# Second feed-forward product: four code parts in place of three and one scaled part, and another cut of ScalarE's loop

**Trace summary.** The page is one execution under the profiler, slowest core; times in us unless marked ns, Lnnn a source line. Parts: engine busy times, 40 slices in busy tenths (PEclk is TensorE's granted clock), DMA queues, the critical chain, the costliest instruction groups (busy, mean ns, idle before and its releaser), DMA issues.

```text
span 1991.6 us, 34066 instructions
## 1 busy us (share of the span) xinstructions
PE 1876.8 (94%) x9081; PEld 1541.2 (77%) x9081; DVE 1617.9 (81%) x2359; ACT 1425.1 (72%) x2952; POOL 1206.3 (61%) x1019
## 2 busy tenths in 40 slices
PE   7779998989898989989999999999999999999998
PEld 7667787778787868877788878878878788788876
DVE  5478887878787878866889888988888888888887
ACT  5277676667575757656787778777877787778775
POOL 2034443434343434446797779777977788788776
PEclk9889999999999999989999999999999999999999
DMA  7423343333333334238301100110011011101100
GB/s 272 146 55 97 113 118 107 112 112 112 111 114 107 116 109 112 87 129 321 114 14 43 43 23 21 43 43 19 24 43 43 1 43 43 43 0 42 43 22 22
DMA packets 140351, 158.48 MB, mean 80 GB/s; under 512 B 72929, under 2 KB 85473, under 8 KB 138161
## 3 DMA queue, kind: packets, MB, share of 16 engines
q1 hardware_dynamic: 140208, 157.07, 25.0%
HBM read 96.61 MB, written 60.42 MB: 79 GB/s over the span
## 4 chain that ended last, share of the span: by engine, by line
PE 72%; DVE 11%; issue 6%; ACT 6%; POOL 1%; ACTq 0%; DVEq 0%; POOLq 0%
PE score L1672 11%; PE score L1675 10%; PE work L1049 8%; PE work L1687 8%; PE work L1004 6%; PE work L1085 6%; PE tbank L1702 5%; PE tbank L1705 5%; PE work L1705 3%; PE tbank L1071 3%; PE work L1702 3%; DVE y L1576 2%; ACT prob L756 2%; DVE total L901 2%; DVE pT L866 2%
## 5 line engine op out<-in xcount | busy, mean ns | idle before, releaser
L1576 DVE SCALAR_TENSOR_TENSOR y<-score,s_col,y 128x512 f32<-128x512 f32 x768 | 575.6, 750 | 136.3 <-ACT y L1490 95.7
L1443 POOL TENSOR_TENSOR z_sum<-z_sum,z_part 128x512 f32<-128x512 f32 x320 | 411.3, 1300 | 46.3 <-ACT z_part L1507 44.5
L1431 POOL TENSOR_TENSOR a<-y,a 128x512 fp32r<-128x512 f32 x256 | 331.6, 1295 | 170.6 <-ACT y L1499 152.9
L1672 PE MATMUL score<-hT,w 128*128 128x512 f32 x1024 | 404.6, 395 | 2.5 <-issue 0.5
L1675 PE MATMUL score<-hT,w 128*128 128x512 f32 x1024 | 399.5, 390 | 0.0
L645 POOL TENSOR_TENSOR prob<-prob,inv 128x1232 f32<-128x1232 f32 x64 | 144.1, 2251 | 392.4 <-DVE inv L903 392.4
L1507 ACT ACTIVATE z_part<-tbank,s_col 128x512 f32<-128x512 f32 x320 | 209.8, 687 | 117.1 <-PE tbank L1705 108.5
L756 ACT ACTIVATE prob<-prob,neg_peak 128x77 f32<-128x77 f32 x1024 | 275.0, 356 | 2.2 <-DVE neg_peak L895 2.2
L1672 PEld LDWEIGHTS score<-hT,w 128*128 128x128 f32 x1024 | 192.1, 188 | 64.8 <-DVE y L1576 14.7
L1687 PE MATMUL work<-a,w 128*128 128x512 f32 x768 | 218.9, 393 | 5.0 <-POOL a L1431 4.9
L1675 PEld LDWEIGHTS score<-hT,w 128*128 128x128 f32 x1024 | 192.3, 188 | 37.4
(11 more groups left out here) (113 smaller groups left out, 3386.9 us busy)
## 6 DMA issues: line engine op xcount, KB each, us to landing
x_sb<-in_x SPq DMA_DIRECT2D x16, 1024.0 KB, 6.3
res<-in_x SPq DMA_DIRECT2D x64, 256.0 KB, 3.4
w_kept_dram<-made SPq DMA_DIRECT2D x16, 1024.0 KB, 5.1
x_kept_dram<-res SPq DMA_DIRECT2D x64, 256.0 KB, 2.0
x<-x_kept_dram SPq DMA_DIRECT2D x16, 1024.0 KB, 5.2
out_x<-x SPq DMA_DIRECT2D x64, 256.0 KB, 2.4
w<-w_kept_dram SPq DMA_DIRECT2D x16, 576.0 KB, 11.7
codes<-in_fc_q SPq DMA_DIRECT2D x32, 256.0 KB, 5.4
```

Of the source, the lines that this page charges most:

```text
L1431: nc.gpsimd.tensor_tensor(a[:, f % 2, LO, :], y[:, f % 2, :], a[:, f % 2, HI, :].bitcast(F32), ALU.subtract).then_inc(a_lo, 1)
L1443: nc.gpsimd.tensor_tensor(z_sum[:, c + 1, :], z_sum[:, c + 1, :], z_part[part_of(f, c)][:, :], ALU.add).then_inc(z_added, 1)
L1576: nc.vector.scalar_tensor_tensor(out=y[:, f % 2, :], in0=g_bank[:, k, :], scalar=s1_col[:, k, f:f + 1], in1=y[:, f % 2, :], op0=ALU.mult, ...
L1672: nc.tensor.matmul(g_bank[:, k, :], w[f][:, hi], hT[par][:, HI, k, :], start=True, stop=False)
```

**Timings so far.**

| what | value |
|---|---|
| median time | 1989.01 us (three runs) |
| time of the profiled execution | 1993.69 us |
| its span | 1991.6 us |
| PE busy | 1876.8 us, 94% of the span |
| DVE busy | 1617.9 us, 81% |
| ACT busy | 1425.1 us, 72% |
| POOL busy | 1206.3 us, 61% |
| a `z_sum` addition on POOL (L1443) | 320 of 1300 ns |
| a `z_part` scaling on ACT (L1507) | 320 of 687 ns |
| PE in the chain that ended last | 72% of the span |

**Reference program.**

```python
def _dequant(q, scales, g):                      # g = 128
    K, N = q.shape
    w = (q.astype(jnp.float32) - 128.0).reshape(K // g, g, N) * scales[:, None, :]
    return w.reshape(K, N)

x = x + xattn(layernorm(x), ctx, ctx, mask, ...)
h = layernorm(x) * gamma + beta                  # 16 x 512 rows, 512 columns
y = silu(h @ _dequant(fc1_q, fc1_scales, 128) + fc1_bias)      # 512 -> 2048
z = y @ _dequant(fc2_q, fc2_scales, 128) + fc2_bias            # 2048 -> 512
x = x + 0.5 * z
```

**Change tried.** The scaled part goes: its weights, its buffers, its preparation, its bank's role and `take_s` on ScalarE. All four column parts are codes, `z_sum[:, c]` for part `c`. `route` now gives VectorE parts 0 and 1 in every step, part 2 in steps 6, 9, 11, 12 and 15, and part 3 in step 15; the rest goes by ScalarE and GpSimd, with four buffers in place of three. For each sequence that is 38 VectorE operations on `z_sum` (27 before) and 24 GpSimd additions (20 before). In the attention stage the issue of the code loads and the stores of the prepared weights moves from SyncE's queue to ScalarE's. ScalarE's feed-forward loop over pairs of sequences, whose edge was at the end of a sequence, now has it at step 7; before, `run` had `with eng.Fori(1, BATCH // 2 - 1) as pair: body(pair * 2, 0); body(pair * 2 + 1, 1)`.

```diff
-NS = 3
-DW = DM - NS * P
+NS = 4
-W2_HI, W2_LO = slice(CODES, CODES + DW), slice(CODES + DW, CODES + 2 * DW)
-W_FIRST = slice(0, CODES + 2 * DW)
+CODE_LO = slice(CODES, 2 * CODES)
-PARTS = 3
+PARTS = 4
+BY_VECTOR = (6, 9, 11, 12)
 def route(f, c):
-    if c == 0 or f == NF - 1 or (c == 1 and f not in (1, 2, 3, 4, 5, 13)):
+    if c < 2 or f == NF - 1 or (c == 2 and f in BY_VECTOR):
         return "vector"
     return "side" if f else "set"
...
@@ on_sync, attention
-            keep_made(b - 1)
-            load_codes(b)
...
@@ on_gpsimd, attention (float_scaled and scale_codes go too)
-            lo_scaled(b - 1)
...
@@ on_scalar, attention
+                elif g == 1:
+                    keep_made(b - 1)
+                    load_codes(b)
+                    a_his(b, par, g - 1)
...
-                if g == 3:
-                    hi_scaled(b)
...
-    g_bank, s_bank, z_bank = attn.score, attn.work[0], [attn.work[1]] + attn.tbank
+    g_bank, z_bank = attn.score, attn.work + attn.tbank
...
-    TURN_H = {11: 2, 12: 1, 13: 2, 14: 2}
+    TURN_H = {11: 2, 12: 1, 13: 1, 14: 1}
+    TURN = 7
...
@@ on_scalar, feed_forward
-        run(act, start, body, end)
+        early, late = range(TURN), range(TURN, NF)
+        start()
+        blocks(0, 0, early)
+        blocks(0, 0, late)
+        blocks(1, 1, early)
+        with act.Fori(1, BATCH // 2) as pair:
+            blocks(pair * 2 - 1, 1, late)
+            blocks(pair * 2, 0, early)
+            blocks(pair * 2, 0, late)
+            blocks(pair * 2 + 1, 1, early)
+        blocks(LAST, 1, late)
+        end()
...
@@ on_tensor, feed_forward
             for f in range(NF):
                 fc1(b, par, f, lo)
                 turns(b, f, 0)
-                fc2_scaled(*back(b, f, 2))
-                turns(b, f, 1)
-                fc2_codes(*back(b, f, 2), 0, lo)
-                turns(b, f, 2)
-                fc2_codes(*back(b, f, 2), 1, lo)
-                turns(b, f, 3)
-                fc2_codes(*back(b, f, 2), 2, lo)
-                turns(b, f, 4)
+                for c in range(NS):
+                    fc2_codes(*back(b, f, 2), c, lo)
+                    turns(b, f, c + 1)
```

More of the change, by code:

```diff
@@ L43 @@
 NF = FF // P
-NS = 3
-DW = DM - NS * P
+NS = 4
 CODES = NS * P + DM
 CODE_HI = slice(0, CODES)
-W2_HI, W2_LO = slice(CODES, CODES + DW), slice(CODES + DW, CODES + 2 * DW)
-W_FIRST = slice(0, CODES + 2 * DW)
-CODE_LO = slice(CODES + 2 * DW, 2 * CODES + 2 * DW)
-W_ROW = 2 * CODES + 2 * DW
-PARTS = 3
+CODE_LO = slice(CODES, 2 * CODES)
+W_ROW = 2 * CODES
+PARTS = 4
+BY_VECTOR = (6, 9, 11, 12)
 def route(f, c):
-    if c == 0 or f == NF - 1 or (c == 1 and f not in (1, 2, 3, 4, 5, 13)):
+    if c < 2 or f == NF - 1 or (c == 2 and f in BY_VECTOR):
         return "vector"
@@ L473, in attention @@
     aT = sb("aT", [P, 2, 2, KT, SEQ], F32R)
[L474 to L477, removed]
+    q1, q2 = ff_weights
+    codes = sb("codes", [P, CODES], I32)
     made = sb("made", [P, W_ROW], F32R)
@@ L505, in attention @@
     code_f, code_hi, code_lo, lo_summed = (sem(n) for n in ("code_f", "code_hi", "code_lo", "lo_summed"))
-    s_raw, s_f, s_hi, s_lo = (sem(n) for n in ("s_raw", "s_f", "s_hi", "s_lo"))
     any_lo, all_lo, lo_turned = sem("any_lo"), sem("all_lo"), sem("lo_turned")
@@ L532, in load_x @@
                 head.load_x(sp, b)
[L534 to L551, removed]
         def load_mask(b, par):
@@ L625, in end @@
             ff_head.load_w(sp, UNDER - 1)
-            keep_made(LAST)
             for t in range(TT):
@@ L646, in norm @@
                                         ALU.mult).then_inc(normed, 1)
[L648 to L656, removed]
         def float_codes(f):
-            nc.gpsimd.tensor_scalar(made[:, CODE_LO].bitcast(F32), codes[:, DW:DW + CODES], -ZERO_POINT, None,
+            nc.gpsimd.tensor_scalar(made[:, CODE_LO].bitcast(F32), codes[:, :], -ZERO_POINT, None,
                                     ALU.add).then_inc(code_f, 1)
@@ L668, in lo_codes @@
                                     made[:, CODE_HI].bitcast(F32), ALU.subtract).then_inc(code_lo, 1)
[L670 to L675, removed]
         def codes_ready(f):
             if exists(f):
-                pool.wait_ge(codes_in, f * 48 + 48)
+                pool.wait_ge(codes_in, f * 32 + 32)
                 wait(pool, made_kept, f * 16)
@@ L706, in body @@
             gather_lo(b - 1, 1 - par)
-            float_scaled(b)
             add_bo(pool, b - 1, 2)
@@ L710, in body @@
             norm(b + 1, 0)
-            scale_codes(b)
             add_bo(pool, b - 1, 3)
@@ L716, in end @@
             ff_head.on_gpsimd(pool)
-            lo_scaled(LAST)
             gather_lo(LAST, 1)
@@ L759, in exps, with load_codes, keep_made @@
                     ins.then_inc(exp_done, 1)
+        def load_codes(f):
+            if exists(f):
+                nc.scalar.dma_start(codes[:, 0:DM], one(q2.rearrange("(f p) n -> f p n", p=P), f)
+                             .rearrange("o p n -> (o p) n")).then_inc(codes_in, 16)
+                nc.scalar.dma_start(codes[:, DM:2 * DM].rearrange("p (k n) -> p k n", n=P),
+                             one(q1.rearrange("(k p) (f n) -> f p k n", p=P, n=P), f)
+                             .rearrange("o p k n -> (o p) k n")).then_inc(codes_in, 16)
+        def keep_made(f):
+            if exists(f):
+                act.wait_ge(code_lo, f + 1)
+                act.wait_ge(lo_summed, f + 1)
+                nc.scalar.dma_start(one(w_dram, f).rearrange("o p n -> (o p) n").bitcast(F32),
+                             made[:, :].bitcast(F32)).then_inc(made_kept, 16)
         def hi_codes(f):
-            act.wait_ge(codes_in, f * 48 + 48)
+            act.wait_ge(codes_in, f * 32 + 32)
             wait(act, made_kept, f * 16)
-            nc.scalar.activation(made[:, CODE_HI], codes[:, DW:DW + CODES], ACT.Identity,
+            nc.scalar.activation(made[:, CODE_HI], codes[:, :], ACT.Identity,
                                  bias=minus_zero[:, 0:1]).then_inc(code_hi, 1)
-        def hi_scaled(f):
-            act.wait_ge(s_f, f + 1)
-            nc.scalar.activation(made[:, W2_HI], scaled[:, :], ACT.Copy).then_inc(s_hi, 1)
         def sum_lo(f, par):
@@ L777, in sum_lo @@
                 wait(act, any_lo, f)
-                nc.scalar.activation(codes[:, DW:DW + CODES].bitcast(F32), made[:, CODE_LO].bitcast(F32), ACT.Abs,
+                nc.scalar.activation(codes[:, :].bitcast(F32), made[:, CODE_LO].bitcast(F32), ACT.Abs,
                                      accum_out=lo_sum[:, par:par + 1]).then_inc(lo_summed, 1)
@@ L838, in end @@
             sum_lo(LAST, 1)
+            keep_made(LAST)
         run(act, start, body, end)
@@ L1211, in load_w @@
     def load_w(sp, f):
-        sp.dma_start(w[f][:, W_FIRST].bitcast(F32), w_dram[f, :, W_FIRST].bitcast(F32)).then_inc(w_in[f], 16)
+        sp.dma_start(w[f][:, CODE_HI].bitcast(F32), w_dram[f, :, CODE_HI].bitcast(F32)).then_inc(w_in[f], 16)
     def load_w_lo(sp, f):
@@ L1333, in feed_forward @@
         sem(n) for n in ("g_full", "y_begun", "added", "a_hi3", "silu_done", "a_lo3"))
-    s_full, s_taken, z_full, out_ready = sem("s_full"), sem("s_taken"), sem("z_full"), sem("out_ready")
+    z_full, out_ready = sem("z_full"), sem("out_ready")
     z_scaled, z_added, z_summed, z_turned = (sem(n) for n in ("z_scaled", "z_added", "z_summed", "z_turned"))
@@ L1442, in add_z @@
                         pool.wait_ge(z_added, tally(b, f - 1, c, ("side",)))
-                    nc.gpsimd.tensor_tensor(z_sum[:, c + 1, :], z_sum[:, c + 1, :], z_part[part_of(f, c)][:, :],
+                    nc.gpsimd.tensor_tensor(z_sum[:, c, :], z_sum[:, c, :], z_part[part_of(f, c)][:, :],
                                             ALU.add).then_inc(z_added, 1)
@@ L1510, in scale_z @@
                     act.wait_ge(z_full, (b * NF + f) * NS + (c + 1))
-                    wait(act, z_turned, (b - 1) * KT + (c + 2))
-                    nc.scalar.activation(z_sum[:, c + 1, :], z_bank[c][:, :], ACT.Identity,
-                                         scale=s2_col[:, c, f:f + 1], bias=b2_col[:, c + 1:c + 2]
+                    wait(act, z_turned, (b - 1) * KT + (c + 1))
+                    nc.scalar.activation(z_sum[:, c, :], z_bank[c][:, :], ACT.Identity,
+                                         scale=s2_col[:, c, f:f + 1], bias=b2_col[:, c:c + 1]
                                          ).then_inc(z_scaled, 1)
[L1516 to L1522, removed]
         def make_r(b, par, t):
@@ L1535, in start, with blocks @@
             act.wait_ge(halved, 2)
[L1536 to L1541, removed]
+        def blocks(b, par, fs):
+            for f in fs:
+                begin(b, f)
                 if f - 1 in NEXT_H:
@@ L1544, in body @@
                 activate(*back(b, f, 1))
-                if f == 1:
-                    take_s(b - 1)
                 for c in range(NS + 1):
@@ L1555, in body @@
                     make_r(b, par, RES[f])
```

(29 more changed lines are left out.)

**Forecast.** VectorE was to replace TensorE as the feed-forward limit: 66.7 us of work a sequence, about 67.2 with small waits, nearly the old period; attention added 0 us. Hence 1990 us, no change that matters, range 1975 to 2006.

**Outcome.** Slower: a run takes 1.0% more time than it did.

The changed kernel takes 2009.07 us (median of four runs, 2008.19 to 2009.91), the kernel before 1988.72 us beside it: a ratio of 1.0103, 95% interval 1.0085 to 1.012. The profiled execution of the kernel after took 2009.53 us, its span is 2007.7 us.

A forecast was written before the change was run, and what follows sets the result against it.

The forecast's parts named there:

- TensorE's saving of 0.227 us a step: Feed-forward stage: one matmul fewer in each of 16 steps, 0.227 us each, saves TensorE 3.6 us a sequence on the path.
- VectorE as the new limit at 66.7 us a sequence: Feed-forward stage: with 11 more operations VectorE needs 66.7 us a sequence against TensorE's 62.7, so VectorE becomes the limit.
- small waits should bring the period to about 67.2: Feed-forward stage: VectorE's 66.7 us plus small waits give about 67.2 us a sequence, nearly the old period.
- figure for TensorE alone, 62.7 us: Feed-forward stage: after losing one matmul a step, TensorE alone would need about 62.7 us a sequence, 58 us less in all.
- GpSimd falling behind by 1 us a sequence for 16 us: Feed-forward hand-overs with VectorE: one GpSimd wait of 1 us a sequence gives 2006 us; slower had chance 0.36 overall.
- ScalarE's loop edge hidden at step 7: Feed-forward loop edge of ScalarE: TensorE's idle 1.15 us fits a wait there, expected hidden at step 7, not counted again.
- Attention worth 0 us: Attention stage: a few small operations leave ScalarE and GpSimd, three DMA issues a sequence reach ScalarE; taken as 0 us.

**Why the prediction missed.**

The change takes 58 us of matmuls from TensorE and came out 20 us slower. Two things happened: the feed-forward stage got 52.7 us longer, for which VectorE's new work, in steps that were already full, is the largest single cause that the runs show (with it taken back alone the kernel took 1976.7 us in place of 2009.1), and the attention stage got 36.6 us shorter, which a mere shift of ScalarE's code gives as well. The forecast of 1990 us had neither; that it lies only 19 us off is luck, for the two errors cancel in part.

**TensorE's saving of 0.227 us a step: right, where nothing else is in a step.** Plain steps went from 3.85 to 3.63 us. Steps 0, 4, 6 and 15 of a sequence kept that saving, 0.85 us in all; steps with other work lost it and more.

**VectorE as the new limit at 66.7 us a sequence: its work was sized rightly, the period was not.** A sequence in the changed kernel runs from 1165.88 to 1235.77 us by VectorE's first output, 69.89 us; six waits of 0.5, 0.73, 0.63, 0.53, 0.47 and 0.17 us stand in it, so the work is 66.9 us. The step of the prediction that failed is "small waits should bring the period to about 67.2": it set the means of two engines over a whole sequence side by side and allowed 0.5 us for the rest. The period is 70.3 us. (Its figure for TensorE alone, 62.7 us, does not follow from its own rows either: 67.2 less 3.6 is 63.6. Little hangs on it, as VectorE's 66.7 is above both.) A reading of this is that VectorE's load is uneven, and that with one PSUM bank for each part the engines cannot run far ahead of each other, so that an engine's slack in one step hardly pays for another. It fits the stretch below; the banks were not varied.

The prediction overlooked something about the part that left. It gathered in one bank over all steps, so that TensorE did not wait for that bank to be emptied between steps, and it stood first in TensorE's second product; now a part whose bank VectorE must have emptied stands there. Waits of the second product's weight loads between 1068 and 1884 us (total us, times, longest us), the longest line of the kernel after and then the only line of the kernel before:

```profile
PEld work L1658 <- DVE z_sum L1557: 52.8, 155, 0.4
```

```profile
PEld work L1687 <- POOL a L1431: 5.3, 5, 1.2
```

With two smaller lines of this kind, 7.9 and 4.0 us, these loads waited 64.7 us for VectorE's `z_sum` operations, where before they waited for none. How much of the lost time this order costs by itself, apart from VectorE's load, no run shows.

VectorE's uneven load shows most clearly in steps 5 to 9, where it also makes the statistics of the next sequence. VectorE in the changed kernel over these steps, in order of time:

```profile
1177.48 2.33 DVE L1542 SCALAR_TENSOR_TENSOR y<-score,s_col,y 128x512 f32<-128x512 f32 x3
1179.73 1.40 DVE L1557 SCALAR_TENSOR_TENSOR z_sum<-work,s_col,z_sum 128x512 f32<-128x512 f32 x2
1181.04 1.28 DVE L1194 BATCH_NORM_STATS2 stats<-x 128x6 f32<-128x512 f32 x2
1182.24 2.31 DVE L1542 SCALAR_TENSOR_TENSOR y<-score,s_col,y 128x512 f32<-128x512 f32 x3
1184.46 1.40 DVE L1557 SCALAR_TENSOR_TENSOR z_sum<-work,s_col,z_sum 128x512 f32<-128x512 f32 x2
1185.78 0.68 DVE L1194 BATCH_NORM_STATS2 stats<-x 128x6 f32<-128x512 f32 x1
1186.38 2.31 DVE L1542 SCALAR_TENSOR_TENSOR y<-score,s_col,y 128x512 f32<-128x512 f32 x3
1188.61 1.40 DVE L1557 SCALAR_TENSOR_TENSOR z_sum<-work,s_col,z_sum 128x512 f32<-128x512 f32 x2
1189.92 0.68 DVE L1194 BATCH_NORM_STATS2 stats<-x 128x6 f32<-128x512 f32 x1
...
1191.00 2.29 DVE L1542 SCALAR_TENSOR_TENSOR y<-score,s_col,y 128x512 f32<-128x512 f32 x3
1193.20 1.40 DVE L1557 SCALAR_TENSOR_TENSOR z_sum<-work,s_col,z_sum 128x512 f32<-128x512 f32 x2
1194.52 0.74 DVE L1557 SCALAR_TENSOR_TENSOR z_sum<-tbank,s_col,z_sum 128x512 f32<-128x512 f32 x1
1195.18 2.31 DVE L1542 SCALAR_TENSOR_TENSOR y<-score,s_col,y 128x512 f32<-128x512 f32 x3
1197.41 1.40 DVE L1557 SCALAR_TENSOR_TENSOR z_sum<-work,s_col,z_sum 128x512 f32<-128x512 f32 x2
1199.54 2.32 DVE L1542 SCALAR_TENSOR_TENSOR y<-score,s_col,y 128x512 f32<-128x512 f32 x3 [0.73 <-ACT y L1460]
```

From 1177.48 to 1198.73 us (the last pair of `z_sum` operations begins at 1197.41 and they start 0.66 us apart) VectorE does 21.25 us of work without a gap; TensorE's five steps, counted from one step's first matmul to the next's, take 4.05, 3.66, 4.74, 4.25 and 4.81 us in the mean over the sequences, 21.51 in all. In the chain that ended last, VectorE takes over from TensorE in this stretch and gives back 9.5 us later (start, length, what):

```profile
1183.80 0.05 DVE y L1542
...
1193.34 0.50 PE score L1638
```

Between these two the chain has nothing but VectorE and its sequencer: there VectorE sets the time. With eleven of VectorE's `z_sum` operations cut, steps 5 and 7 to 9 gave back 1.36 us of the 1.84 that the whole sequence did. The same stretch in the kernel before, its beginning and its end:

```profile
1199.03 2.33 DVE L1576 SCALAR_TENSOR_TENSOR y<-score,s_col,y 128x512 f32<-128x512 f32 x3 [0.86 <-ACT y L1490]
1201.27 0.74 DVE L1591 SCALAR_TENSOR_TENSOR z_sum<-work,s_col,z_sum 128x512 f32<-128x512 f32 x1
1201.92 1.28 DVE L1225 BATCH_NORM_STATS2 stats<-x 128x6 f32<-128x512 f32 x2
...
1217.35 0.74 DVE L1591 SCALAR_TENSOR_TENSOR z_sum<-tbank,s_col,z_sum 128x512 f32<-128x512 f32 x1
1218.99 2.33 DVE L1576 SCALAR_TENSOR_TENSOR y<-score,s_col,y 128x512 f32<-128x512 f32 x3 [0.89 <-ACT y L1490]
```

There it was 18.98 us of work (1199.03 to 1218.01), which five steps of 3.85 us just cover; five steps of 3.63 us are 18.15 us. So even VectorE's old load is 0.8 us too long there for the pace of sixteen matmuls. That is worked out from the traces; no run spread the statistics over other steps.

**What is shown of the causes.** With eleven of VectorE's 38 `z_sum` operations cut to 8 of 512 columns, so that it had its old number of full ones, the changed kernel went from 2009.1 to 1976.7 us, 32 us and the largest single share. With ScalarE's row work (the layer norm's rows and the residual's) moved ahead of its scalings, out of the way of `y`, it took 1990.6 us, 18.5 us less, with nothing left out of the result. With ten of GpSimd's 24 additions cut it took 1999.5 us, 9.5 us less; that is what became of the way in which the prediction thought it could be slower, GpSimd falling behind by 1 us a sequence for 16 us: it is real, but smaller. With all three together it took 1953.5 us, and a sequence 67.1 us, the old period with a matmul less in each step. The feed-forward stage then lasts 1079.5 us, against 1080.5 in the kernel before: the three account for the 52.7 us that it got longer, and not for the 58 us that the matmuls that left should have saved. What holds that back is only partly known. One piece is seen: with all three relieved, the edge of ScalarE's loop at step 7 lies open, once in two sequences. From the chain that ended last in that kernel:

```profile
1231.73 0.68 ACT z_part L1479
1232.42 1.72 issue
1234.40 0.79 ACT y L1462
1235.21 0.76 DVE y L1544
```

ScalarE stands 1.72 us before `y`, for nothing that the profile shows, and VectorE waits 1.43 us for it. The rest, spread over steps 1 to 3, 7 to 9 and 11 to 14, stays open: VectorE's uneven load is a part of it by the sums above, and its rival, the hand-over through single PSUM banks, was not tried by itself. That rival is far from ruled out: in this kernel the second product's weight loads still wait 36.7 us for VectorE's `z_sum` operations between 1068 and 1884 us.

**ScalarE's loop edge hidden at step 7: right for this kernel**, in which VectorE waits 0.24 us at the turn at 1256.58 us. It is worth little: with the old loop put back alone the kernel took 2010.5 us, no difference clear of the spread, and its feed-forward stage was 3.0 us longer in the trace. But the gain was counted on top of a TensorE that sets the period, and that no longer held.

**Attention worth 0 us: wrong by 37 us.** In the kernel before, ScalarE stood idle for 7.5 to 8.3 us at each of the five turns of its attention loop (5.26 and 2.98 us in one of them), 40.6 us in all. With 20 idle instructions put ahead of that loop and nothing else changed, the kernel before fell from 1989.4 to 1952.0 us, with the same feed-forward period (67.05 us against 67.08). In the changed kernel this idle time is gone too; its ScalarE program happens to stand differently, which is the likely reason, though no run moved its code alone. The prediction priced the instructions that the change moves in this stage, and not the idle time that was there. The Trainium skill, "Runtime: NRT & Kernel Launch", section "Instruction fetch mechanics", says that a taken branch to a place outside the two pages of instructions at hand forces a fetch before execution can go on. The idle time at the loop's edge, and its going with a shift of the code, agree with that; the pages themselves no trace here shows.

So the measured 20 us understate the change's cost: against the kernel before with its code shifted, 1952.0 us, the changed kernel is 57 us slower, 51.8 us of it by the traces in the feed-forward stage (1133.2 against 1081.4) and 7.1 us in what comes before it.

**What to carry to other kernels.**

Where engines hand over through single buffers, compare their loads step by step and not by their sums over a loop: work taken from the busiest engine comes back only in the steps in which every other engine has room, and work given to another engine should go into steps in which that engine waits. Before crediting a change with a gain in a stage that it hardly touches, look for idle time at loop edges in the trace, and shift the code by some idle instructions in the old kernel as a control. An engine relieved in an experiment tells a bound, not a budget: what it gives back is the distance to the next limit.

**What the runs showed of the hardware.**

A turn of ScalarE's attention loop left it idle for 7.5 to 8.3 us, and for nothing after a shift by 20 instructions, so that 37 us, 1.9% of this kernel, hung on the length of the code ahead of a loop.

When a pair of matmuls had to wait, its second matmul also started later after its first. TensorE in the changed kernel, in order of time:

```profile
1198.21 0.50 PE L1658 MATMUL work<-a,w 128*128 128x512 f32 x1
1198.54 0.40 PE L1661 MATMUL work<-a,w 128*128 128x512 f32 x1
...
1199.43 0.39 PE L1658 MATMUL tbank<-a,w 128*128 128x512 f32 x1
1199.66 0.39 PE L1661 MATMUL tbank<-a,w 128*128 128x512 f32 x1
```

A pair that waited for VectorE starts its second matmul 0.33 us after the first (1198.21 to 1198.54), where it is 0.23 us in one that did not (1199.43 to 1199.66). Between 1000 and 1900 us the 172 pairs of the second product that began more than 0.27 us after the matmul before them (start to start) show 0.336 us (median), the 526 that began 0.22 to 0.24 us after it 0.228. So in this kernel a late hand-over cost about 0.1 us on top of its wait.
